# Second linear attention of a two-layer graph network: queries node by node, denominators as row factors, output product from fp16 halves

## The chip, the cores and the metric

The kernel runs on one core of a Trainium2 chip. The metric is the time of one execution on the device in microseconds (us), the median of several runs. Below, PE is TensorE, DVE VectorE, ACT ScalarE, POOL GpSimd and SP SyncE.

## The reference, cut to what matters

The whole computation is two layers on a graph of 1250 nodes with 512 features. Each adds a graph network and a linear attention over all nodes to x, and then an expert network. The part that is changed is the linear attention of the second layer:

```python
def _L1_mix_ref(x, W_qkv, W_proj, b_proj):       # x is [1, 1250, 512]
    H = 8; E = 64; scale = E ** (-0.5)
    qkv = (x @ W_qkv.T).reshape(B, N, 3, H, E)
    q_ = jax.nn.relu(q) + scale
    k_ = jax.nn.relu(k) + scale
    kv = jnp.einsum('bnhe,bnhf->bhef', k_, v)
    k_sum = jnp.sum(k_, axis=1)
    z = 1.0 / (jnp.einsum('bnhe,bhe->bnh', q_, k_sum) + 1e-6)
    out = jnp.einsum('bnhe,bhef->bnhf', q_, kv) * z[..., None]
    return out.reshape(B, N, C) @ W_proj.T + b_proj

xn = _layernorm(x, axis=-1)
x = x + _L1_gnn_ref(xn, ...) + _L1_mix_ref(xn[None], ...)[0]
```

## The kernel before, in words

The kernel runs stage after stage, each a block with its own instruction streams, hand-written in order for each engine; semaphores order the engines within a block, and a barrier stands between blocks. The nodes lie in 10 tiles of 125 rows (P = 125, T = 10); "node" below often means such a tile. X is the running sum [125, 10, 512]. `xn16` is the transposed normalised input as two fp16 halves, high and low, [128, 2, 4, 1250].

The second attention stands between the edge pass for values and `node_output`, the last part of the graph network. `linear_attention` builds it from the class `LinearAttention`, which the first layer uses too. With `call` 1 and `elu` false it does this:

- ACT and DVE turn the weights of keys, values and queries into fp16 halves (`Halves.high` on ACT, `Halves.low` on DVE, lines 161 and 165). `product3` (line 145) makes a product with 3 fp16 matmuls for each of 4 blocks: high by high, high by low, low by high.
- The loop over nodes: keys into one PSUM bank, values into another, 12 matmuls of 512 columns each; DVE makes relu(k) + scale (line 525), ACT copies v (line 611), DVE adds the bias to X (line 530), and PE adds keys by values to `kvp` in fp32 (line 650, 4 head pairs, each 128x129, the 129th column being the sum of keys). A matmul on fp32 operands stands as two records in the trace.
- Queries: 20 products (4 blocks of features by 5 groups of 250 nodes), features on the partitions, so no transpose is needed; DVE adds relu and scale (line 560). After the first four, PE turns the masked kv matrices (line 713) and multiplies them by the output weights (M, line 719), with copies on ACT (lines 620, 623).
- Denominators: for 5 groups of 250 nodes an fp32 product with 8 columns of key sums (line 728), DVE adds the small constant (line 572) and takes reciprocals on 8 partitions x 250 (line 574).
- Spread: 20 fp32 products with a selection matrix put each head's reciprocal on its 64 feature rows (line 737), and DVE multiplies the queries by it (line 579).
- Output: for each of 10 nodes 4 fp32 matmuls of the scaled queries by M (line 744), and DVE adds the result to X (line 583).

Beside it, ACT and DVE prepare the weights of `node_output`: `centre_ahead` (line 1459 and on) in passes 4 and 5 of the loop, the 8 blocks of W1 in passes 6 to 9, the 4 blocks of W2 in the query part. SP issues the loads of these weights when the block starts.

## Time and profile before

| | us |
|---|---|
| median of 3 runs | 2490.96 (2486.75 to 2492.01) |
| profiled execution | 2488.13 |
| its span | 2486.4 |
| busy PE, DVE, ACT, POOL | 2291.2, 1911.9, 1445.0, 1124.1 |
| granted PE clock, mean of the span | 0.957 |

All times of rows are from the start of the span. A busy PE is a PE that has a matmul in flight; the records of one engine overlap a little, so that sums of durations are above busy time. The granted clock of 1.00 stands for 2.4 GHz and 0.50 for 1.2 GHz.

### The profile page before, as it was taken

The page shows a single profiled execution, that of the slowest core. Times are in us where ns is not written, and L with a number is a line of the kernel's source. Part 1 is how long each engine was busy: PE and PEld are TensorE (multiplying, and loading weights), DVE is VectorE, ACT ScalarE, POOL GpSimd, SP SyncE. Part 2 cuts the span into 40 slices and gives each one's busy share as a digit, 9 for nine tenths or more (in the row PEclk, how much of TensorE's full clock was granted, in tenths as well). Part 3 has the DMA queues.
Part 4 walks back from the last instruction along what each step waited for, and adds up shares of the span by engine and source line. Part 5 has one row for each costly group of instructions (what it writes and reads, how often), then busy time and mean ns, then how long its engine had stood idle before and what let it go on. Part 6 is the DMA issues. An engine that isn't in the chain of part 4 may idle for free. (4 is left out here: it accounts for less than half of the span.)

```text
span 2486.4 us, 39768 instructions
## 1 busy us (share of the span) xinstructions
PE 2291.2 (92%) x11098; PEld 1472.2 (59%) x11098; DVE 1911.9 (77%) x4486; ACT 1445.0 (58%) x3890; POOL 1124.1 (45%) x897
## 2 busy tenths in 40 slices
PE   5999898979799999999997999999999998998767
PEld 3574344645466666666664666666666665745534
DVE  6464564855589999999997999999999984538774
ACT  1120222412488888888887888888888972100621
POOL 6777340000266666666654666666666640021000
PEclk9998899989799999999998999999999998998988
DMA  8000122042365555555544555444444422022001
GB/s 257 2 2 1 24 64 88 14 81 75 89 160 161 159 158 160 158 158 158 158 132 115 112 112 114 100 96 95 97 94 96 97 52 64 1 29 55 0 1 42
DMA packets 281710, 225.96 MB, mean 91 GB/s; under 512 B 181349, under 2 KB 225123, under 8 KB 281625
## 3 DMA queue, kind: packets, MB, share of 16 engines
q0 software_dynamic: 157760, 135.99, 21.7%
q1 hardware_dynamic: 121802, 82.53, 14.5%
q10 hardware_dynamic: 2063, 6.40, 0.8%
q8 instruction: 41, 0.67, 0.1%
q14 instruction: 44, 0.36, 0.1%
HBM read 203.63 MB, written 62.11 MB: 107 GB/s over the span
## 5 line engine op out<-in xcount | busy, mean ns | idle before, releaser
L2049 PE MATMUL pey<-W2Ev,erT 128*125 128x512 f16 x2040 | 468.4, 379 | 0.0
L2049 PE MATMUL pey<-W2Ek,erT 128*125 128x512 f16 x2040 | 468.3, 379 | 0.0
L1780 POOL DMA_INDIRECT hg<-hidden_k,srci x170 | 212.9, 1252 | 361.3 <-POOLq L84 307.7
L2049 PEld LDWEIGHTS pey<-W2Ek,erT 128*125 128x125 f16 x2040 | 272.8, 136 | 136.4 <-issue 0.2
L2049 PEld LDWEIGHTS pey<-W2Ev,erT 128*125 128x125 f16 x2040 | 272.3, 136 | 136.1 <-DVE erT L1820 0.2
L1780 POOL DMA_INDIRECT hg<-hidden_v,srci x170 | 209.6, 1233 | 238.3 <-DVE ehs L1809 225.1
L1809 DVE TENSOR_TENSOR ehs<-peh,hg 125x512 f32<-125x512 f32 x340 | 235.2, 692 | 81.1 <-PE peh L2031 72.8
L1961 ACT ACTIVATE esq<-ehs 125x512 f32<-125x512 f32 x340 | 214.2, 630 | 138.2 <-DVE ehs L1809 138.0
L1787 POOL DMA_INDIRECT eqg<-queries,dsti x170 | 206.0, 1212 | 161.8 <-DVE logits L1852 160.6
L1793 POOL DMA_INDIRECT aggregate<-etot,scati x170 | 232.2, 1366 | 69.8 <-issue 52.0
L1972 ACT ACTIVATE er<-pet,edge_bek,edge_gk 128x125 f32<-128x125 f32 x680 | 250.8, 447 | 0.3 <-PE pet L2039 0.3
L1972 ACT ACTIVATE er<-pet,edge_bev,edge_gv 128x125 f32<-128x125 f32 x680 | 250.9, 448 | 0.1
L247 POOL DMA_INDIRECT counts<-cnum,cidx x170 | 205.3, 1208 | 65.0 <-issue 51.2
L1820 DVE TENSOR_TENSOR erT<-er,erT 128x500 f16<-128x500 f32 x340 | 227.5, 669 | 0.0
L1978 ACT ACTIVATE erT<-er 128x500 f16<-128x500 f32 x340 | 210.9, 620 | 10.8
L1832 DVE TENSOR_SCALAR exh<-ehs,ers 125x512 f32<-125x512 f32 x340 | 206.7, 608 | 0.6
L2039 PE MATMUL pet<-ident,exh 125*128 125x125 f32 x1360 | 203.1, 271 | 0.0
L2039 PEld LDWEIGHTS pet<-ident,exh 125*128 125x128 f32 x1360 | 170.3, 142 | 53.4 <-issue 1.8
L1894 DVE SCALAR_TENSOR_TENSOR ewv<-pey,logits 125x512 f32<-125x512 f32 x170 | 114.6, 674 | 3.3 <-PE pey L2049 3.0
L1840 DVE TENSOR_TENSOR eprod<-pey,eqg 125x512 f32<-125x512 f32 x170 | 114.2, 672 | 2.5 <-PE pey L2049 2.5
L1915 DVE TENSOR_TENSOR ewp<-ewv,ewp 125x512 f16<-125x512 f32 x170 | 115.4, 679 | 0.1
L1847 DVE TENSOR_REDUCE ered<-eprod 125x16 f32<-125x512 f32 x170 | 115.4, 679 | 0.1
(447 smaller groups left out, 4083.7 us busy)
## 6 DMA issues: line engine op xcount, KB each, us to landing
ef<-in_edge_attr SPq DMA_DIRECT2D x340, 64.0 KB, 4.4
edr<-in_dst SPq DMA_DIRECT2D x170, 61.0 KB
counts<-shared ACTq DMA_DIRECT2D x1, 3750.0 KB, 12.9
aggregate<-shared SPq DMA_DIRECT2D x1, 2937.0 KB, 20.2
shared<-counts SPq DMA_DIRECT2D x10, 273.4 KB
counts<-cnum,cidx POOLq DMA_INDIRECT x170, 2.6
hg<-hidden_k,srci POOLq DMA_INDIRECT x170, 5.6
eqg<-queries,dsti POOLq DMA_INDIRECT x170, 5.4
```

Of the source, the lines that this page charges most:

```text
L247: g.indirect_dma_start(out=self.cnt[:, :], out_offset=bass.IndirectOffsetOnAxis(ap=self.cidx[:, c:c + 1], axis=0), in_=self.cnum16[:, c:c ...
L1780: g.indirect_dma_start(out=hg[:, u % RB, :], out_offset=None, in_=tab[mode][:, :], in_offset=bass.IndirectOffsetOnAxis(ap=env.srci[:, c:c ...
L1787: g.indirect_dma_start(out=qg[:, x % RB, :], out_offset=None, in_=tab["q"][:, :], in_offset=bass.IndirectOffsetOnAxis(ap=env.dsti[:, x:x + ...
L1793: g.indirect_dma_start(out=agg[:, :], out_offset=bass.IndirectOffsetOnAxis(ap=env.scati[:, x:x + 1], axis=0), in_=tot[:, x % RB, :], in_of ...
L1809: dve.tensor_tensor(hs[:, u % 2, :], pe_h[u % 2][0:P, :], hg[:, u % RB, :], ALU.add).then_inc(f["hs"], 1)
L1820: dve.tensor_tensor(rT[:, u % RB, 1, :], r32[:, u % RB, :], rT[:, u % RB, 0, :], ALU.subtract).then_inc(f["r_lo"], 1)
L1832: dve.tensor_scalar(xh[:, u % 2, :], hs[:, u % 2, :], rs[:, u:u + 1], None, ALU.mult).then_inc(f["xh"], 1)
L1961: act.activation(sq[:, :], hs[:, u % 2, :], ACT.Square, accum_out=ssq[:, u:u + 1]).then_inc(f["sq"], 1)
L1972: last = act.activation(r32[:, u % RB, sl(k)], pt[u % 2][:, sl(k)], ACT.Relu, scale=G[:, k:k + 1], bias=BE[:, k:k + 1])
L1978: act.activation(rT[:, u % RB, 0, :], r32[:, u % RB, :], ACT.Copy).then_inc(f["r_hi"], 1)
L2039: last = pe.transpose(pt[u % 2][:, sl(k)], xh[:, u % 2, sl(k, 128)], env.ident[0:P, 0:P])
L2049: last = pe.matmul(py[u % 2][0:P, :], rT[:, u % RB, r, sl(k)], W2[:, w2, k, :], start=(k == 0 and r == w2), stop=(k == KC - 1 and r == 1))
```

## The change

The second layer gets a class of its own, `SecondAttention`; `linear_attention` becomes `second_attention`. `LinearAttention` stays in the file for the first layer.

- The queries are made in the loop of keys and values, two passes behind, with nodes on the partitions (125x512, like keys and values), from 12 matmuls each. Their weights become halves ahead of the loop instead of in its fourth pass. All eight PSUM banks are used: two each for keys, values, queries and kv.
- Denominators: DVE writes the key sums of each head pair as 128x125 factors (`kb`); PE multiplies them by the identity, so that every partition of `q_ps[0]` holds the key sums of all 512 features; ACT copies them (`row`). For each node DVE multiplies q by this row, adds up over the 64 features of each head, takes the reciprocal of 8 values for each row and multiplies q by it (`scale_q`, five instructions, each waiting for the one before).
- Output: PE transposes the scaled queries (4 for each node), ACT writes the high fp16 half, DVE the low one; M is kept as two fp16 halves (ACT high, DVE low); the product is `product3`, 12 fp16 matmuls. DVE adds it to X, with the factor that undoes the scales.
- The halves of W2 for the next stage are made in the output loop instead of in the query part.

The diff, with `...` where lines are left out:

```diff
--- before.py
+++ after.py
@@ -745,17 +745,202 @@
             last.then_inc(s["mix_y_ps"], 1)
 
 
-def linear_attention(env, call, w, elu, ahead):
+class SecondAttention:
+
+    QZ, MS = 4096.0, 1.0 / 64
+
+    def __init__(self, env, w, ahead, carved, banks):
+        self.env, self.w, self.ahead, self.split = env, w, ahead, w.halves_of
...
+        self.qz, self.qT = carved("lqz", [P, 2, D]), carved("lqT", [128, 2, 2, KC * P], F16)
+        self.SCALE = 64 ** -0.5 * UP
+
+
+    def dve(self, dve):
+        s, X, BO, ahead = self.s, self.env.X, self.w.bias, self.ahead
+        for k in range(KC):
+            for n in "kv":
+                self.split[n].low(dve, k)
+        dve.memset(self.v[:, :, :, :], 1.0).then_inc(s["ones"], 1)
+        dve.memset(self.on[:, :], 1.0).then_inc(s["ones"], 1)
+        for k in range(KC):
+            self.split["q"].low(dve, k)
+        for t in range(T + 2):
+            if t < T:
+                u = t % 2
+                dve.wait_ge(s["k_ps"], t + 1)
+                if t >= 2:
+                    dve.wait_ge(s["kv"], t - 1)
+                dve.tensor_scalar(self.kf[:, u, :], self.k_ps[u][0:P, :], 0.0, self.SCALE, ALU.max, ALU.add).then_inc(s["kf"], 1)
+                if t == 0:
+                    dve.wait_ge(self.env.sem("mix_other_weights"), 64 * 2)
+                dve.tensor_tensor(X[:, t, :], X[:, t, :], BO[:, :], ALU.add).then_inc(s["xb"], 1)
+            if t >= 2:
+                dve.wait_ge(s["q_ps"], t - 1)
+                dve.tensor_scalar(self.q[:, t - 2, :], self.q_ps[t % 2][0:P, :], 0.0, self.SCALE, ALU.max, ALU.add).then_inc(s["q"], 1)
+            if 4 <= t < 4 + len(ahead.to_centre):
+                centre_ahead(dve, ahead, t - 4)
+            if 6 <= t < T:
+                for k in range(2 * t - 12, 2 * t - 10):
+                    ahead.W1.low(dve, k)
+        dve.wait_ge(s["kv"], T)
+        dve.wait_ge(s["ones"], 2)
+        for j in range(KC):
+            kv = self.kv_of(j, 129)
+            dve.tensor_scalar(self.kb[:, j, :], self.on[:, :], kv[:, 128:129], None, ALU.mult).then_inc(s["ksum"], 1)
+            dve.tensor_tensor(self.kvbd[:, j, :], kv[:, 0:128], self.env.bd[:, :], ALU.mult).then_inc(s["kvbd"], 1)
+        dve.wait_ge(s["q"], T)
+        dve.wait_ge(s["row"], 1)
+        for i in range(T + 2):
+            if i < T:
+                self.scale_q(dve, i)
+            if i == 0:
+                for j in range(KC):
+                    dve.wait_ge(s["m_hi"], j + 1)
+                    dve.scalar_tensor_tensor(self.M[:, 1, j, :], self.kvp[j % 2][:, :], self.MS / UP, self.M[:, 0, j, :],
+                                             ALU.mult, ALU.subtract).then_inc(s["m"], 1)
+            if 1 <= i <= T:
+                t = i - 1
+                dve.wait_ge(s["t_hi"], t + 1)
+                dve.tensor_tensor(self.qT[:, t % 2, 1, :], self.k_ps[t % 2][:, 0:KC * P], self.qT[:, t % 2, 0, :], ALU.subtract)\
+                   .then_inc(s["t_lo"], 1)
+            if 2 <= i < 2 + KC:
+                ahead.W2.low(dve, i - 2)
+            if i >= 2:
+                t = i - 2
+                dve.wait_ge(s["y"], t + 1)
+                dve.wait_ge(s["xb"], t + 1)
+                dve.scalar_tensor_tensor(X[:, t, :], self.v_ps[t % 2][0:P, :], 1.0 / (self.QZ * self.MS), X[:, t, :], ALU.mult, ALU.add)\
+                   .then_inc(s["x"], 1)
+
+    def scale_q(self, dve, t):
+        s, q, z = self.s, self.q[:, t, :], self.z[:, t, :]
+        if t:
+            dve.wait_ge(s["sum"], t)
+        dve.tensor_tensor(self.prod[:, :], q, self.row[:, :], ALU.mult).then_inc(s["prod"], 1)
+        dve.wait_ge(s["prod"], t + 1)
+        dve.tensor_reduce(self.sum[:, t, :], self.prod[:, :].rearrange("p (h d) -> p h d", h=NE), AX.X, ALU.add).then_inc(s["sum"], 1)
+        dve.wait_ge(s["sum"], t + 1)
+        dve.tensor_scalar(z, self.sum[:, t, :], 1.0 / (self.QZ * UP), 1e-6 * UP / self.QZ, ALU.mult, ALU.add).then_inc(s["den"], 1)
+        dve.wait_ge(s["den"], t + 1)
+        dve.reciprocal(z, z).then_inc(s["z"], 1)
+        dve.wait_ge(s["z"], t + 1)
+        if t >= 2:
+            dve.wait_ge(s["turned"], t - 1)
+        dve.tensor_tensor(self.qz[:, t % 2, :].rearrange("p (h d) -> p h d", h=NE), q.rearrange("p (h d) -> p h d", h=NE),
+                          z.unsqueeze(2).to_broadcast([P, NE, D // NE]), ALU.mult).then_inc(s["qz"], 1)
+
+    def act(self, act):
+        s, ahead = self.s, self.ahead
+        act.wait_ge(self.env.sem("mix_kv_weights"), 16 * 3)
+        for k in range(KC):
+            for n in "kv":
+                self.split[n].high(act, k)
+        act.wait_ge(self.env.sem("mix_other_weights"), 64 * 2)
+        for k in range(KC):
+            self.split["q"].high(act, k)
+        act.wait_ge(s["ones"], 1)
+        for t in range(T):
+            u = t % 2
+            if t >= 6:
+                act.wait_ge(ahead.centred, 3 * len(ahead.to_centre))
+                for k in range(2 * t - 12, 2 * t - 10):
+                    ahead.W1.high(act, k)
+            act.wait_ge(s["v_ps"], t + 1)
+            if t >= 2:
+                act.wait_ge(s["kv"], t - 1)
+            act.activation(self.v[:, u, :, 0:128], self.v_ps[u][0:P, :].rearrange("p (j m) -> p j m", j=KC), ACT.Copy, scale=1.0 / UP)\
+               .then_inc(s["v"], 1)
+        act.wait_ge(s["row_ps"], 1)
+        act.activation(self.row[:, :], self.q_ps[0][0:P, :], ACT.Copy).then_inc(s["row"], 1)
+        for j in range(KC):
+            act.wait_ge(s["kvT_ps"], j // 2 * 2 + 2)
+            act.activation(self.kvT[:, j, :], self.kv_of(j, 128), ACT.Copy).then_inc(s["kvT"], 1)
+        for j in range(KC):
+            act.wait_ge(s["m_ps"], j + 1)
+            act.activation(self.M[:, 0, j, :], self.kvp[j % 2][:, :], ACT.Copy, scale=self.MS / UP).then_inc(s["m_hi"], 1)
+        for t in range(T):
+            act.wait_ge(s["turned"], t + 1)
+            if t >= 2:
+                act.wait_ge(s["y"], t - 1)
+            act.activation(self.qT[:, t % 2, 0, :], self.k_ps[t % 2][:, 0:KC * P], ACT.Copy).then_inc(s["t_hi"], 1)
+            if t < KC:
+                ahead.W2.high(act, t)
+
+    def pe(self, pe):
+        s, env, split = self.s, self.env, self.split
+        rows_of = lambda t: lambda r, k: env.xn16[:, r, k, sl(t)]
+        pe.wait_ge(split["k"].lo, KC)
+        for t in range(T + 2):
+            if t < T:
+                if t >= 2:
+                    pe.wait_ge(s["kf"], t - 1)
+                product3(pe, self.k_ps[t % 2][0:P, :], rows_of(t), split["k"].part(), KC).then_inc(s["k_ps"], 1)
+                if t == 0:
+                    pe.wait_ge(split["v"].lo, KC)
+                if t >= 2:
+                    pe.wait_ge(s["v"], t - 1)
+                product3(pe, self.v_ps[t % 2][0:P, :], rows_of(t), split["v"].part(), KC).then_inc(s["v_ps"], 1)
+            if t >= 2:
+                if t == 2:
+                    pe.wait_ge(split["q"].lo, KC)
+                if t >= 4:
+                    pe.wait_ge(s["q"], t - 3)
+                product3(pe, self.q_ps[t % 2][0:P, :], rows_of(t - 2), split["q"].part(), KC).then_inc(s["q_ps"], 1)
+            if 1 <= t <= T:
+                pe.wait_ge(s["kf"], t)
+                pe.wait_ge(s["v"], t)
+                for j in range(KC):
+                    last = pe.matmul(self.kv_of(j, 129), self.kf[:, (t - 1) % 2, sl(j, 128)], self.v[:, (t - 1) % 2, j, 0:129],
+                                     start=(t == 1 and j % 2 == 0), stop=(t == T and j % 2 == 1))
+                last.then_inc(s["kv"], 1)
+        pe.wait_ge(s["q"], T)
+        pe.wait_ge(s["ksum"], KC)
+        for j in range(KC):
+            last = pe.matmul(self.q_ps[0][0:P, sl(j, 128)], self.kb[:, j, :], env.ident[:, :], start=(j == 0), stop=(j == KC - 1))
+        last.then_inc(s["row_ps"], 1)
+        pe.wait_ge(s["kvbd"], KC)
+        for j in range(KC):
+            pe.transpose(self.kv_of(j, 128), self.kvbd[:, j, :], env.ident[:, :]).then_inc(s["kvT_ps"], 1)
+        pe.wait_ge(env.sem("mix_other_weights"), 64 * 2)
+        for j in range(KC):
+            pe.wait_ge(s["kvT"], 2 * (j % 2) + 2)
+            if j >= 2:
+                pe.wait_ge(s["m"], j - 1)
+            pe.matmul(self.kvp[j % 2][:, :], self.kvT[:, j, :], self.w.out[:, j, :], start=True, stop=True).then_inc(s["m_ps"], 1)
+        for i in range(T + 1):
+            if i < T:
+                pe.wait_ge(s["qz"], i + 1)
+                if i >= 2:
+                    pe.wait_ge(s["t_lo"], i - 1)
+                for k in range(KC):
+                    last = pe.transpose(self.k_ps[i % 2][:, sl(k)], self.qz[:, i % 2, sl(k, 128)], env.ident[0:P, 0:P])
+                last.then_inc(s["turned"], 1)
+            if i >= 1:
+                t = i - 1
+                pe.wait_ge(s["t_lo"], t + 1)
+                if t == 0:
+                    pe.wait_ge(s["m"], KC)
+                if t >= 2:
+                    pe.wait_ge(s["x"], t - 1)
+                product3(pe, self.v_ps[t % 2][0:P, :], lambda r, k: self.qT[:, t % 2, r, sl(k)], lambda r, k: self.M[:, r, k, :], KC)\
+                    .then_inc(s["y"], 1)
+
+
+def second_attention(env, w, ahead):
 
     env.stage += 1
     with ExitStack() as ctx:
-        mix = LinearAttention(env, call, w, elu, carved, env.banks(ctx, "ring", 4), env.banks(ctx, "kvp", 2), None, ahead)
+        mix = SecondAttention(env, w, ahead, lambda n, shape, dt=F32: env.sb(ctx, n, shape, dt), lambda n, count: env.banks(ctx, n, count))
         with env.nc.Block() as block:
             @block.sync
             def _(sp):
@@ -763,9 +948,7 @@
 
             @block.vector
             def _(dve):
-                mix.dve_k(dve)
-                mix.dve_q(dve)
-                mix.dve_out(dve)
+                mix.dve(dve)
 
             @block.scalar
             def _(act):
@@ -2429,7 +2612,7 @@
             env.retire("edge_")
             with ExitStack() as right:
                 out_w = out_weights(env, right, L1)
-                linear_attention(env, 1, mix_w, False, out_w)
+                second_attention(env, mix_w, out_w)
                 left.close()
                 ffn_w = expert_weights(env, left, a["L1_ffn_Wr"], a["L1_ffn_W1"], None, a["L1_ffn_b1"], a["L1_ffn_W2"], a["L1_ffn_b2"],
                                        "left")
```

## Rows read from the trace of the kernel before

**Rows 1.** The page, busy time, share of the span and instructions of each engine.

```profile
PE 2291.2 (92%) x11098; PEld 1472.2 (59%) x11098; DVE 1911.9 (77%) x4486; ACT 1445.0 (58%) x3890; POOL 1124.1 (45%) x897
```

**Rows 2.** Windows: width; PE, PEld, DVE, ACT, POOL busy (records); PE clock; DMA share; GB/s.

```profile
2066.00:2124.00 58.00, 58.00 (x308) 40.30 (x307) 29.56 (x45) 13.14 (x22) 0.00 (x0) 1.00 0.08 20
2124.00:2155.00 31.00, 30.27 (x256) 25.15 (x254) 12.05 (x32) 5.58 (x12) 0.00 (x0) 1.00 0.01 2
2155.00:2163.00 8.00, 7.90 (x38) 3.39 (x39) 5.95 (x7) 0.00 (x0) 0.00 (x0) 1.00 0.00 0
2163.00:2181.00 18.00, 15.53 (x44) 11.35 (x41) 11.92 (x25) 0.00 (x0) 0.00 (x0) 0.65 0.00 0
2181.00:2218.00 37.00, 36.74 (x80) 15.73 (x80) 6.30 (x10) 0.00 (x0) 0.00 (x0) 0.94 0.00 0
```

**Rows 3.** Groups by line, 2060 to 2219: busy us, mean ns, idle before, releaser.

```profile
L145 PE MATMUL ring<-mixv_w,xnT 128*125 128x512 f16 x120 | 27.5, 379 | 0.0
...
L145 PE MATMUL ring<-xnT,mixq_w 128*128 128x250 f16 x240 | 25.9, 269 | 0.0
...
L574 DVE RECIPROCAL mix<-mix 8x250 f32<-8x250 f32 x5 | 8.5, 1703 | 0.2
```

**Rows 4.** Timeline, start, us, engine, line: keys, values and the stage's last addition.

```profile
2060.73 5.35 PE L145 MATMUL ring<-mixk_w,xnT 128*125 128x512 f16 x12 [13.62 <-DVE mixk_w L165]
...
2074.59 2.75 PE L145 MATMUL ring<-mixk_w,xnT 128*125 128x512 f16 x12
...
2117.11 2.75 PE L145 MATMUL ring<-mixk_w,xnT 128*125 128x512 f16 x12
...
2119.70 2.75 PE L145 MATMUL ring<-mixv_w,xnT 128*125 128x512 f16 x12
...
2217.90 0.69 DVE L583 TENSOR_TENSOR X<-X,ring 125x512 f32<-125x512 f32 x1 [2.74 <-PE ring L744]
```

**Rows 5.** Timeline from masking kv to the spread of the denominators.

```profile
2124.41 0.29 DVE L547 TENSOR_TENSOR mix<-kvp,bd 128x128 f32<-128x128 f32 x1 [1.22 <-PE kvp L650]
...
2129.75 0.78 ACT L620 ACTIVATE mix<-kvp 128x128 f32<-128x128 f32 x4 [6.65 <-PE kvp L713]
2130.24 3.86 PE L719 MATMUL kvp<-mixWO_w,mix 128*128 128x512 f32 x8 [0.32 <-ACT mix L620]
...
2131.41 0.60 ACT L623 ACTIVATE mix<-kvp 128x512 f32<-128x512 f32 x1 [0.88 <-PE kvp L719]
...
2167.59 12.95 PE L737 MATMUL ring<-mix,sel 8*128 8x250 f32 x32 [2.01 <-DVE mix L579]
```

**Rows 6.** Windows of the node network in the stage that follows.

```profile
2314.00:2318.00 4.00, 0.90 (x8) 0.67 (x7) 1.47 (x4) 3.46 (x9) 0.00 (x0) 0.64 0.00 0
2318.00:2322.00 4.00, 3.57 (x11) 2.39 (x12) 2.25 (x5) 3.94 (x10) 0.00 (x0) 0.51 0.00 0
...
2326.00:2350.00 24.00, 20.29 (x111) 13.56 (x110) 23.25 (x52) 17.91 (x45) 0.00 (x0) 1.00 0.00 1
```

**Rows 7.** Timeline of that node network: PE and DVE of one node.

```profile
2330.14 0.65 PE L1446 MATMUL opt<-ident,XN 125*128 125x125 f32 x4 [0.73 <-DVE XN L1432]
...
2330.59 0.68 DVE L165 SCALAR_TENSOR_TENSOR W_w<-W_w 128x512 f16<-128x512 f32 x1
2330.62 2.75 PE L145 MATMUL opy<-oW_w,oaT 128*125 128x512 f16 x12
...
2331.19 0.68 DVE L2276 SCALAR_TENSOR_TENSOR X<-opy,X 125x512 f32<-125x512 f32 x1
2331.91 0.69 DVE L410 BATCH_NORM_STATS2 ln_st<-X 125x6 f32<-125x512 f32 x1
...
2332.64 0.18 DVE L412 BATCH_NORM_AGGREGATE ln_mv<-ln_st 125x2 f32<-125x6 f32 x1
```

**Rows 8.** Groups by line: reductions of 512 (page) and of 4096 values.

```profile
L1847 DVE TENSOR_REDUCE ered<-eprod 125x16 f32<-125x512 f32 x170 | 115.4, 679 | 0.1
...
L1459 DVE TENSOR_REDUCE om_w<-oW_w 128x8 f32<-128x4096 f32 x1 | 4.4, 4414 | 0.0
```

More of the change, by code:

```diff
@@ L745, in pe, with kv_of @@
             last.then_inc(s["mix_y_ps"], 1)
-def linear_attention(env, call, w, elu, ahead):
+class SecondAttention:
+    QZ, MS = 4096.0, 1.0 / 64
+    def __init__(self, env, w, ahead, carved, banks):
+        self.env, self.w, self.ahead, self.split = env, w, ahead, w.halves_of
+        self.s = {n: env.sem("lin_" + n) for n in ("k_ps", "v_ps", "q_ps", "kf", "v", "q", "ones", "xb", "kv", "kvbd", "ksum", "kvT_ps", "kvT",
+                                                   "row_ps", "row", "m_ps", "m_hi", "m", "prod", "sum", "den", "z", "qz", "turned", "t_hi",
+                                                   "t_lo", "y", "x")}
+        self.k_ps, self.v_ps, self.q_ps, self.kvp = (banks(n, 2) for n in ("lk", "lv", "lq", "lkv"))
+        self.kf, self.v, self.q = carved("lkf", [P, 2, D]), carved("lvv", [P, 2, KC, 130]), carved("lqq", [P, T, D])
+        self.on, self.kb, self.kvbd = carved("lon", [128, P]), carved("lkb", [128, KC, P]), carved("lkvbd", [128, KC, 128])
+        self.kvT, self.M, self.row = carved("lkvT", [128, KC, 128]), carved("lM", [128, 2, KC, D], F16), carved("lrow", [P, D])
+        self.prod, self.sum, self.z = carved("lprod", [P, D]), carved("lsum", [P, T, NE]), carved("lz", [P, T, NE])
+        self.qz, self.qT = carved("lqz", [P, 2, D]), carved("lqT", [128, 2, 2, KC * P], F16)
+        self.SCALE = 64 ** -0.5 * UP
+    def kv_of(self, j, n):
+        return self.kvp[j // 2][:, j % 2 * 256:j % 2 * 256 + n]
+    def dve(self, dve):
[164 more added lines that the diff above has]
+                    .then_inc(s["y"], 1)
@@ L750, in linear_attention @@
+def second_attention(env, w, ahead):
     env.stage += 1
     with ExitStack() as ctx:
-        place = [0]
-        def carved(shape):
-            place[0] += 1
-            return env.sb(ctx, f"mix{place[0]}", shape)
-        mix = LinearAttention(env, call, w, elu, carved, env.banks(ctx, "ring", 4), env.banks(ctx, "kvp", 2), None, ahead)
+        mix = SecondAttention(env, w, ahead, lambda n, shape, dt=F32: env.sb(ctx, n, shape, dt), lambda n, count: env.banks(ctx, n, count))
         with env.nc.Block() as block:
```

## The prediction, made before the changed kernel was run

> **What bounds the kernel now.** I read the page first: TensorE is busy for 92% of the span [rows 1], so its idle time is not a large pool and work taken from it counts wherever it is the last to finish. Then the windows cut at the borders of the second attention's parts, 2066 to 2218 us [rows 2]: the loop over keys and values (58 us), the queries (31), the denominators (8), their spread over the head rows and the scaling (18), and the output product (37). In the first, second and last TensorE is busy for all or nearly all of the time at the granted clock 1.00, 1.00 and 0.94, while DVE has 29.6, 12.1 and 6.3 us of work: TensorE is the bound. In the fourth the granted clock is 0.65 and its 11.9 us of DVE stand in turns with TensorE; a 2.01 us hole in TensorE stands ahead of it [rows 5]. The last holds the fp32 output product, 36.7 us in 80 records [rows 2]; the groups by line show 27.5 us for values in fp16 halves, as much again for keys (their first group is slower), and 25.9 us for queries [rows 3]. The stage begins on TensorE at 2060.73 and its last instruction, the tenth addition to X, ends at 2217.90 + 0.69 = 2218.6 [rows 4]. The next stage starts behind a barrier, so what the last addition gains is handed on whole.
>
> The profiled execution took 2488.13 us (span 2486.4, 1.7 us around it); the median of the three runs is 2490.96, 2.8 us more. I work in the clock of the profile and add the 2.8 at the end.
>
> **Part 1, queries into the loop.** 20 products of 128x250 go, 10 of 125x512 come, each of 12 matmuls. Columns: 240 x 250 = 60,000 against 120 x 512 = 61,440, so the work on TensorE is the same to 2%. The first two nodes' keys and values are as before, to the key product that starts at 2074.59. From there seven passes of before take 2117.11 - 2074.59 = 42.5 us, 6.07 each; keys to values is 2119.70 - 2117.11 = 2.59 start to start, so the 8 kv records of a pass are 6.07 - 2 x 2.59 = 0.89 [rows 4]. A new pass with a query product is 8.66. Eight of them: 69.3, to 2143.9; then query, kv, query: 2.59 + 0.89 + 2.59, to 2150.0, and 0.16 until the last result is there (2.75 of one group less 2.59): 2150.1. Does a wait come in? DVE has per pass three operations of 0.69 (2.1 us) in 8.66, and once the centring of the next stage's weights, a reduction of 4.4 us [rows 8] and eight scalings of at most 0.69, together under 10 us: the next product that waits for a DVE result behind it is kv of the following pass, more than 10 us on, so TensorE does not feel it. The conversion of the query weights (4 on ACT, 4 on DVE, some 2.9 us with their turn-taking) moves ahead of the first keys: DVE is free from 2062.4, and the first key result comes at 2060.73 + 5.35 = 2066.1 [rows 4], so 0.9 us of cover is left; if it were gone, it would cost at most the 2.9.
>
> **Part 2, the handover from the loop to the output.** Now everything waits in a line. DVE turns the last query (0.7, to 2150.8), then makes four factor tiles and four masked products: the 128x128 operation of before is 0.29, two in succession some 0.2 apart [rows 5], so 8 x 0.2 = 1.6 (between 1.0 and 2.3), to 2152.4. The row of key sums is 8 records like those of kv, 0.89 + 0.2, to 2153.5; ACT copies it (0.60 as for 512 columns [rows 5]), to 2154.1. Scaling of node 0: product and reduction 0.72 each (0.68 for a reduction of 512 values [rows 8]; the dependent successor of a 0.68 operation starts 0.72 behind it [rows 7]), two operations on 125x8, scaled product 0.69. No row shows a reciprocal on 8 values: 0.18 for an aggregate of 125x2 [rows 7] and 1.70 for one on 250 values [rows 3] are the ends. It has 8 values, near the low end: 0.2 for each. (At 1.70 the loop would be 15 us longer; the width of 8 against 250 excludes more than some 0.3.) Sum 2.4, to 2156.6. Beside it ACT copies kvT (0.78) and TensorE makes M, four products of 0.86 plus 0.60 of ACT each [rows 5]. Its second half waits for DVE's low halves, which stand behind the scaling of node 0. At full clock the four low halves are done at 2160.3; with TensorE at 1.2 GHz its four products cost 1.7 each and they are done at 2162.8. TensorE is idle for 2.2 us and then works in scraps: that is the pattern in which the clock fell at 2167 [rows 5, 2], and again at 2314 to 2318, where the window's clock is 0.64 [rows 6]. But M itself is 3.4 us of dense work. I take the middle, 2161.5. DVE then starts on node 1.
>
> **Part 3, the output loop.** It takes the place of the denominators (8), the spread (18) and the fp32 product (37 us). TensorE per node: four transposes, 0.48 from the first to the product behind them at full clock, then 2.59 [rows 7, 4]: 3.1 us with gaps. DVE per node: scaling 2.4 as above (1.44 + 0.4 + 0.61, the last followed by an independent operation, which starts 0.60 behind one of 0.68 [rows 7]), low half of the transposed query 0.60 (like that of a weight block), addition to X 0.61: 3.66 us. DVE is the new bound, by 0.5 us a node. The order of waits agrees: the product of node t starts 3.1 us into DVE's pass and its result is there 2.3 us into the next, where DVE asks for it at 3.0; 0.7 us of slack. Four conversions of W2 come between, 0.61 each, moved here from the query part, where they were hidden; here they cost 2.4 in all. From node 1: 9 x 3.66 + 2.4 = 35.4, to 2196.9; last low half 0.6, product 2.75, X 0.7: 2201.0. If the clock is low at the first product, it takes 5.2 instead of 2.6 and the recovery costs some 2.6; in half the cases this holds, so 1.3 to 1.5 more: 2202.5.
>
> That is 2218.6 - 2202.5 = 16.1 us earlier. The split of the sum: queries 0 (the loop is longer by what the part had), handover about 12 us (2150.1 to 2162) against the 4.6 of kvT and M before, and 40.5 us against 63.5. Profiled: 2488.1 - 16.1 = 2472.0. Median: 2474.9, written 2475.
>
> **A rule against the change.** In the one stage that is built like the new loop, the node network at 2326 to 2350 us, DVE is busy for 23.25 of 24 us, TensorE for 20.29 with holes between its groups of 12, one of 0.73 us ahead of a group that runs at full rate [rows 7], and the granted clock is 1.00 [rows 6]. The Trainium skill (TensorE: Matmul & The Clock Gate, A second HAM failure mode: psum-queue depth-cycling) says that short idles between groups of matmuls, with results cycling through PSUM banks, make the clock swing between its two rates. By this case's row the loop stays at 2.4 GHz and the sum stands; by that rule it would be the slower rival below.
>
> **Rivals.**
> (a) The clock does not fall at the handover. For it: 3.4 us of dense M in the middle, and the loop of the node network. Against: the falls at 2167 and 2316. Then the low halves of M end at 2160.3 and nothing is lost at the first product: X ends at 2200.3, 18.3 us earlier: 2472.7.
> (b) The output loop runs by the latency of its chain (DVE, TensorE, ACT, DVE) and not by DVE's work, or the clock is low for two or three products. 0.7 us of slack is thin, and ACT's conversion of W2 stands ahead of its copy of the transposed query, waiting for DVE, in the first four nodes. At 0.5 us a node, 5 us, with a second low product 2.6: 2482.
> (c) Slower. After the handover the clock stays at 1.2 GHz: for 13 us of the spread TensorE was busy without a hole and the granted clock was near a half [rows 2, 5]. Then a node costs TensorE 2 x (0.48 + 2.59) = 6.1 us and up to 6.3 with its waits: ten are 63 from 2163.5, and X ends at 2226.5 + 0.9: 8.8 us later, 2500. It decides from 5.5 us a node. Against: those records had 8 rows of 128, and the same clock came back within 5 us of the fp32 product (its window has 0.94); at 2318 to 2322 it was 0.51 and then 1.00 [rows 2, 6].
> (d) The gain is not handed on: the next stage waits for a transfer. Against: its first instruction on each engine starts behind the barrier, and its own loads too. No change: 2490.
>
> **How the numbers follow.** Forecast 0.55, (a) 0.20, (b) 0.17, (c) 0.04, (d) 0.04. Around each I allow 2 us for the repeat of the runs (2486.75 to 2492.01). Low end 2469: (a) less 2, with factor tiles at 1.0 us and not 1.6, and half a microsecond less for M. High end 2484: (b) plus 2. A measurement of this kernel tells 0.2%, 5 us, from no change. Faster by more: forecast, (a), (b) = 0.92; same 0.04 from (d), slower 0.04 from (c).
>
> **What would show it.** The first output product with 512 columns in fp16 starts at 2165 to 2168, and the last addition to X ends at 2200 to 2206. The key, value and query products have no hole from 2066 to 2150, and windows there show clock 1.00. In the output part DVE is busy for over 90% and TensorE for 80 to 88%, at a granted clock of 1.00 but for its first 5 us. The operations on 125x8 have 0.15 to 0.25 us. Wrong would be: a pass of the first loop over 8.8 us, passes of the output loop over 4.1 us, a granted clock near 0.5 after 2175, or a next stage that takes longer than before from its first instruction on.

## The result

| | before | changed |
|---|---|---|
| median of 4 runs, us | 2488.86 (2486.18 to 2492.01) | 2472.70 (2471.37 to 2473.26) |
| ratio, 95% interval | | 0.9935 (0.9919 to 0.9950) |
| span of the profiled execution, us | 2486.4 | 2471.1 |
| mean granted clock | 0.957 | 0.958 |

The change takes 16.2 us off the median; 16.1 were forecast. (The four runs of before are the three of the forecast and one more beside the changed kernel.)

The page of the changed kernel, busy time of each engine, against [rows 1]:

```profile
PE 2270.1 (92%) x10986; PEld 1458.9 (59%) x10986; DVE 1925.7 (78%) x4510; ACT 1451.9 (59%) x3901; POOL 1125.4 (46%) x897
```

TensorE has 21.1 us less to do, DVE 13.8 us more. The stage, from the first weight conversion on ACT to the last addition to X, ran from 2055.71 to 2218.59 (162.9 us) and now runs from 2056.67 to 2202.40 (145.7 us): 17.1 us. It began 1.0 us later, and what follows it took 0.9 us longer (267.8 and 268.7 us to the end of the span), which are differences of two executions in stages that no edit touches. 17.1 - 1.0 - 0.9 is the span's 15.3 but for rounding.

Windows of the changed kernel, columns as in [rows 2]:

```profile
2066.00:2145.00 79.00, 79.00 (x403) 53.32 (x402) 31.76 (x50) 10.18 (x18) 0.00 (x0) 1.00 0.07 18
2145.00:2155.00 10.00, 7.44 (x40) 5.27 (x39) 4.57 (x13) 1.68 (x6) 0.00 (x0) 0.91 0.00 0
2155.00:2165.00 10.00, 6.03 (x17) 2.84 (x16) 7.71 (x15) 3.38 (x6) 0.00 (x0) 0.84 0.01 2
2165.00:2170.00 5.00, 5.00 (x23) 3.12 (x22) 4.36 (x10) 1.80 (x3) 0.00 (x0) 0.82 0.01 3
2170.00:2200.00 30.00, 26.25 (x126) 15.34 (x124) 27.26 (x53) 5.15 (x9) 0.00 (x0) 1.00 0.00 1
```

The key loop, now with the queries in it, is full on TensorE at clock 1.00, as the loop and the query part were. In the two windows of the handover TensorE is busy for 7.4 and 6.0 of 10 us and the granted clock is below 1. From 2170 on DVE is busy for 27.3 of 30 us (part of the waits of the last two nodes included) and TensorE for 26.3, at 1.00.

The handover of the changed kernel in its timeline (start, us, engine, line, idle before):

```profile
2147.14 2.75 PE L145 MATMUL lq<-mixq_w,xnT 128*125 128x512 f16 x12
...
2149.93 0.69 DVE L789 TENSOR_SCALAR lqq<-lq 125x512 f32<-125x512 f32 x1 [2.79 <-PE lq L145]
...
2152.16 1.11 PE L909 MATMUL lq<-ident,lkb 128*125 128x128 f32 x8 [2.26 <-DVE lkb L799]
...
2154.00 0.69 DVE L829 TENSOR_TENSOR lprod<-lqq,lrow 125x512 f32<-125x512 f32 x1 [1.79 <-ACT lrow L864]
...
2154.38 3.05 PE L919 MATMUL lkv<-mixWO_w,lkvT 128*128 128x512 f32 x4 [0.30 <-ACT lkvT L867]
...
2155.65 0.20 DVE L835 RECIPROCAL lz<-lz 125x8 f32<-125x8 f32 x1
...
2157.93 2.10 PE L919 MATMUL lkv<-mixWO_w,lkvT 128*128 128x512 f32 x4 [0.50 <-DVE lM L809]
...
2161.31 0.68 DVE L829 TENSOR_TENSOR lprod<-lqq,lrow 125x512 f32<-125x512 f32 x1
...
2164.82 3.75 PE L145 MATMUL lv<-lM,lqT 128*125 128x512 f16 x12
```

The last query product starts at 2147.14 and DVE turns its result at 2149.93. TensorE waits 2.26 us for the factor tiles, DVE multiplies by the row of key sums from 2154.00 and is free for node 1 at 2161.31, 11.4 us after it took the last query. The first output product takes 3.75 us and not 2.75.

The steady part of the output loop and its end:

```profile
2185.72 0.68 DVE L829 TENSOR_TENSOR lprod<-lqq,lrow 125x512 f32<-125x512 f32 x1
...
2189.39 0.68 DVE L829 TENSOR_TENSOR lprod<-lqq,lrow 125x512 f32<-125x512 f32 x1
...
2196.28 5.39 PE L145 MATMUL lv<-lM,lqT 128*125 128x512 f16 x24
...
2196.99 0.68 DVE L814 TENSOR_TENSOR lqT<-lk,lqT 128x500 f16<-128x500 f32 x1 [0.17 <-ACT lqT L875]
...
2201.71 0.69 DVE L822 SCALAR_TENSOR_TENSOR X<-lv,X 125x512 f32<-125x512 f32 x1 [1.90 <-PE lv L145]
```

```profile
L835 DVE RECIPROCAL lz<-lz 125x8 f32<-125x8 f32 x10 | 2.0, 203 | 0.3
```

A node takes 2189.39 - 2185.72 = 3.67 us. The reciprocal on 8 values takes 0.203.

One thing beside the change moved between the executions. The first key group, on a slow TensorE, took 5.35 us before [rows 4]; in the changed kernel the clock rose earlier:

```profile
2061.69 4.14 PE L145 MATMUL lk<-mixk_w,xnT 128*125 128x512 f16 x12 [13.61 <-DVE mixk_w L165]
```

The granted clock of 2063.70 to 2065.80 is 0.83 there; before, of 2062.70 to 2064.70, as long after the start, it is 0.50. In all ten kernels below the group took 5.33 to 5.38 us. So below, beside each stage time, stands the stage less its first key group: before 157.5, changed 141.6, a difference of 15.9 us. That is what the change did; 1.2 of the 17.1 are this accident.

### The profile page after: what moved, and what is told of

Read it like the earlier page. It is cut to its first block and busy times, and to the rows that moved or that the text cites. A ratio compares the mean times of both kernels' runs of the same rounds, so it can differ in the third digit from the quotient of the medians.

```text
span 2471.1 us, 39581 instructions
## 1 busy us (share of the span) xinstructions
PE 2270.1 (92%) x10986; PEld 1458.9 (59%) x10986; DVE 1925.7 (78%) x4510; ACT 1451.9 (59%) x3901; POOL 1125.4 (46%) x897
```

## The experiments

Theory: TensorE bounded most of the old stage; in the new one the output loop is bound by DVE, with TensorE 0.6 us a node to spare, and between the loops a line of waits leaves TensorE idle. Rivals: the fewer passes of the fp16 product made the gain; or the new loop runs by the latency of its chain. All timed in 3 rounds beside the kernel before; ratios are to that.

| kernel | median, us | ratio, 95% interval | stage, us | less first key group |
|---|---|---|---|---|
| before | 2488.86 | | 162.9 | 157.5 |
| changed | 2472.70 | 0.9935 (0.9919 to 0.9950) | 145.7 | 141.6 |
| e1, fp32 output product | 2471.76 | 0.9928 (0.9912 to 0.9945) | 143.1 | 137.7 |
| e2, before with fp16 output product | 2484.58 | 0.9979 (0.9970 to 0.9989) | 157.6 | 152.2 |
| e3, W2 in the key loop | 2471.37 | 0.9929 (0.9913 to 0.9946) | 144.9 | 139.5 |
| e4, two more matmuls a node | 2474.47 | 0.9936 (0.9917 to 0.9956) | 147.1 | 141.7 |
| e5, factor tiles early | 2470.67 | 0.9926 (0.9910 to 0.9943) | 144.1 | 138.8 |
| e6, queries between the outputs | 2456.54 | 0.9867 (0.9851 to 0.9884) | 132.2 | 126.8 |
| e7, TensorE kept busy | 2471.23 | 0.9927 (0.9911 to 0.9944) | 145.7 | 140.3 |
| e8, one product on GpSimd | 2475.77 | 0.9942 (0.9926 to 0.9959) | 146.8 | 141.5 |
| e9, e6 with fp32 output product | 2465.62 | 0.9907 (0.9889 to 0.9925) | 138.7 | 133.3 |
| e10, queries in one block | 2474.98 | 0.9942 (0.9925 to 0.9958) | 146.7 | 141.4 |

Differences of 1 to 3 us between the kernels lie within the intervals of the ratios; for those the stage's own trace is the evidence, one execution each. The expectations of e1, e3 to e5, e7 and e8 reckon from the changed kernel's whole stage, 145.7, with its fast first group; to hold a stage of the table against their ranges, take 1.2 us off it.

**e1, the output product in fp32.**

```diff
-                dve.tensor_tensor(self.qT[:, t % 2, 1, :], self.k_ps[t % 2][:, 0:KC * P], self.qT[:, t % 2, 0, :], ALU.subtract)
-                    dve.scalar_tensor_tensor(self.M[:, 1, j, :], ...)
-                product3(pe, self.v_ps[t % 2][0:P, :], ..., KC).then_inc(s["y"], 1)
+                for k in range(KC):
+                    last = pe.matmul(self.v_ps[t % 2][0:P, :], self.qT[:, t % 2, sl(k)], self.M[:, k, :], start=(k == 0), stop=(k == KC - 1))
```

> The changed kernel with the output product in fp32: ACT copies the turned queries whole, M stays fp32, four fp32 matmuls per node (8 records of 0.43 us, 3.43) in place of twelve fp16 ones (2.59); DVE makes no low halves, neither of M nor of the queries. The stage, from the first conversion on ACT to the last addition to X, took 162.9 us before and 145.7 after. My theory (the output loop of the changed kernel is bound by DVE, 3.67 us a node, TensorE has 0.6 us to spare): now TensorE is the bound with 0.5 + 3.43 = 3.9 to 4.0 a node, +3 us in the loop, but the four low halves of M are gone from the handover, -3 to -4.5; stage 142 to 148 us, median within 3 us of the changed kernel's. Rival (the gain came from TensorE's fewer passes in the output product): the 40 x 0.215 = 8.6 us come back, stage 153 to 155, median 2481.

Its handover and its last addition, and a pass of its output loop, from the timeline, and the window:

```profile
2154.20 0.69 DVE L789 TENSOR_SCALAR lqq<-lq 125x512 f32<-125x512 f32 x1 [2.79 <-PE lq L145]
...
2160.76 0.68 DVE L819 TENSOR_TENSOR lprod<-lqq,lrow 125x512 f32<-125x512 f32 x1
...
2171.18 0.59 PE L916 MATMUL lk<-ident,lqz 125*128 125x125 f32 x4
2171.61 3.60 PE L926 MATMUL lv<-lM,lqT 128*125 128x512 f32 x8
2175.04 0.59 PE L916 MATMUL lk<-ident,lqz 125*128 125x125 f32 x4
...
2201.86 0.69 DVE L812 SCALAR_TENSOR_TENSOR X<-lv,X 125x512 f32<-125x512 f32 x1 [2.74 <-PE lv L926]
```

```profile
2170.00:2195.00 25.00, 25.00 (x81) 12.33 (x80) 21.18 (x41) 4.57 (x9) 0.00 (x0) 1.00 0.00 0
```

TensorE goes from node to node in 2175.04 - 2171.18 = 3.86 us without a hole and DVE is busy for 21.2 of 25: the bound has changed engines and costs 0.2 us a node. The pass shown has a conversion of W2 in it and takes no longer than 3.86 us: these conversions, 2.4 us of DVE, now lie under TensorE's work. So from node 1 to the end of the last addition it is 41.8 us against the changed kernel's 41.1. The handover is 4.8 us shorter (DVE is at node 1 6.6 us behind its last query), since no low half of M stands in it; 0.7 of this is M, which ran slowly in the changed kernel's execution and stands in its line (e7). Together 3.9 us less stage, and a median that can't be told from the changed kernel's. The rival, +8 us, is refuted: the fp16 product brings 0.7 us in the output part and costs more than that in the handover.

**e2, the kernel before with the fp16 product alone.** Scaled queries (ACT high, DVE low, in the place of the key and value weights) and M as halves, `product3` for the output.

```diff
+                act.activation(self.q16[0][:, j, sl(m, NB)], self.qT[:, j, sl(m, NB)], ACT.Copy, scale=4096.0 * UP)
+                dve.scalar_tensor_tensor(self.q16[1][:, j, sl(m, NB)], qT[:, j, sl(m, NB)], 4096.0 * UP, self.q16[0][:, j, sl(m, NB)],
+                                         ALU.mult, ALU.subtract)
+                product3(pe, ring[t % 4][0:P, :], lambda r, k: self.q16[r][:, k, sl(t)], lambda r, k: self.M16[:, r, k, :], KC)
```

> The kernel before with nothing changed but the output product: scaled queries and M as two fp16 halves (ACT high, DVE low), twelve fp16 matmuls per node. If TensorE's work is what the output product costs there: 36.7 us of product become 26 to 28, less what DVE's 20 added low halves of 128x250 cost in the spread (its unit is 0.83 us with 0.42 of DVE, so they should fit, with 1 to 3 us at the end); stage 162.9 - 7 to - 9 = 154 to 156, median 2480 to 2483. Rival (the spread becomes DVE's bound and eats it): stage 160 to 163, no change of the median.

The start of its output product, and the window of it:

```profile
2182.43 1.08 PE L145 MATMUL ring<-mix,mixk_w 128*125 128x512 f16 x2 [1.59 <-DVE mixv_w L595]
```

```profile
2180.00:2212.00 32.00, 29.78 (x123) 17.78 (x121) 8.90 (x16) 0.90 (x3) 0.00 (x0) 0.87 0.00 1
```

5.3 us less stage: less than the 7 to 9 expected, and more than the rival's 0 to 3. From the first output product to the stage's end it is 29.7 us in place of 37.5, 7.8 less, and the product starts 2.5 us later in the stage than before (2182.43 - 2054.58 against 2181.05 - 2055.71), because the last low halves stand in a line behind the spread. So in the old structure, where TensorE was the bound, the same halves are worth 5 us.

**e3, the W2 conversions in the key loop.**

```diff
             if 6 <= t < T:
                 for k in range(2 * t - 12, 2 * t - 10):
                     ahead.W1.low(dve, k)
+                ahead.W2.low(dve, t - 6)
...
-            if 2 <= i < 2 + KC:
-                ahead.W2.low(dve, i - 2)
```

> The changed kernel with the four conversions of W2 (ACT high, DVE low) moved from the output loop into passes 6 to 9 of the key loop, where TensorE covers them. Theory (DVE bounds the output loop): 4 x 0.61 = 2.4 us less, stage 143.3, and all nodes of the output loop take 3.67 us. Rival (a chain of latencies bounds it): the first nodes take as long as before, 0 to 0.5 us less.

2.1 us less (141.6 to 139.5), for 2.4 expected. Where the other 0.3 went is to be seen at its first output product, on a slow TensorE, which DVE now waits for longer (idle in brackets):

```profile
2162.94 4.49 PE L145 MATMUL lv<-lM,lqT 128*125 128x512 f16 x12
...
2167.47 0.69 DVE L821 SCALAR_TENSOR_TENSOR X<-lv,X 125x512 f32<-125x512 f32 x1 [1.50 <-PE lv L145]
```

In the changed kernel DVE waited 0.47 us there, 1.0 less; M's first products, at full clock here, give 0.75 back. Without these two it is 2.4: work taken from DVE shortens the loop by its own length, as in a loop bound by DVE.

**e4, two more matmuls a node.**

```diff
+                for r in range(2):
+                    pe.matmul(self.q_ps[1][0:P, :], self.qT[:, t % 2, 0, sl(r)], self.M[:, 0, r, :], start=True, stop=True)
```

> The changed kernel with two more fp16 matmuls of 512 columns per node behind the output product, into a bank that nobody reads: 0.43 us more of TensorE a node. Theory (DVE bounds the loop, TensorE has 0.6 us a node to spare): stage 145.7 to 146.6. Rival (TensorE or the chain through it bounds the loop): +0.43 a node, 4.3 us, stage 150.

Two nodes of its loop, and the window:

```profile
2186.14 0.68 DVE L829 TENSOR_TENSOR lprod<-lqq,lrow 125x512 f32<-125x512 f32 x1
...
2189.81 0.68 DVE L829 TENSOR_TENSOR lprod<-lqq,lrow 125x512 f32<-125x512 f32 x1
```

```profile
2170.00:2195.00 25.00, 23.88 (x117) 14.57 (x116) 24.10 (x48) 5.03 (x9) 0.00 (x0) 1.00 0.00 1
```

3.67 us a node, as before; TensorE's busy time rises to 23.9 of 25 us. The stage is 147.1, above the range as it was written, but by its first key group; less that it is 141.7 against 141.6. TensorE had the time to spare.

**e5, the factor tiles ahead of the last query.** The eight DVE instructions move ahead of its conversion in the loop's last pass.

```diff
+            if t == T + 1:
+                self.factors(dve)
             if t >= 2:
                 dve.wait_ge(s["q_ps"], t - 1)
```

> The changed kernel with the factor tiles and the masked kv (DVE, 8 instructions of 0.28 us, 1.6 together) ahead of DVE's conversion of the last query, while TensorE is still at that query's product. Theory (the handover is one line of waits, of which these are 2.2 us): TensorE's row of key sums follows the last query product without the hole of 2.26 us; stage 145.7 - 2.2 = 143.5. Rival (the clock falls at another place, or M is the end of the line): 0 to 1 us less.

```profile
2145.90 2.75 PE L145 MATMUL lq<-mixq_w,xnT 128*125 128x512 f16 x12
...
2148.49 1.04 PE L914 MATMUL lq<-ident,lkb 128*125 128x128 f32 x8
...
2156.82 0.68 DVE L834 TENSOR_TENSOR lprod<-lqq,lrow 125x512 f32<-125x512 f32 x1
```

The rows, of its timeline, show the row of key sums directly behind the last query product (2148.49 - 2145.90 = 2.59) and DVE at node 1 at 2156.82, 10.9 us behind the start of that product; in the changed kernel 14.2. The stage is 2.8 us shorter for 2.2 expected; M's first products ran at full clock here (0.75), and the first addition to X waited 0.4 longer for its product. The handover is on the path.

**e6, the query products between the output products.** Keys and values alone in the loop; then query 0, row, turned kv, query 1, half of M, query 2, the other half, query 3; and for each node:

```diff
+        for t in range(T):
+            if t + 1 < T:
+                turn(t + 1)
+            pe.wait_ge(s["t_lo"], t + 1)
...
+            product3(pe, self.v_ps[t % 2][0:P, :], lambda r, k: self.qT[:, t % 2, r, sl(k)], lambda r, k: self.M[:, r, k, :], KC)
+            if t + 4 < T:
+                query(t + 4)
```

> The changed kernel with the query products taken out of the key loop again and set behind it, between the steps of the output: query 0, row of key sums, turned kv, query 1, M, query 2, M, query 3, and then for each node transposes, output product, the query four nodes on. All instructions are the same ones. Theory (the handover of 11.4 us leaves TensorE idle, and the output loop leaves it 0.6 us a node): TensorE has from the end of the key loop 25.9 (queries) + 0.9 + 0.5 + 3.4 + 4.8 + 25.9 = 61.4 us of work, DVE some 50, so the stage is 68.5 to the loop's end + 61.4 + 1 to 4 = 131 to 134 us, median 2458 to 2461. Rival (waits between the engines in the mixed loop take it back): stage 138 to 146.

One step of its loop on TensorE, and two windows:

```profile
2150.41 0.59 PE L919 MATMUL lk<-ident,lqz 125*128 125x125 f32 x4
2150.84 2.75 PE L145 MATMUL lv<-lM,lqT 128*125 128x512 f16 x12
2153.43 2.75 PE L145 MATMUL lq<-mixq_w,xnT 128*125 128x512 f16 x12
2156.03 0.59 PE L919 MATMUL lk<-ident,lqz 125*128 125x125 f32 x4
```

```profile
2125.00:2140.00 15.00, 15.00 (x73) 9.71 (x72) 11.02 (x22) 4.83 (x12) 0.00 (x0) 1.00 0.00 0
2140.00:2175.00 35.00, 35.00 (x176) 23.09 (x174) 28.48 (x54) 5.82 (x10) 0.00 (x0) 1.00 0.00 1
```

TensorE is busy for 15 of 15 and 35 of 35 us at clock 1.00, right through what was the handover; a step is 5.62 us (0.43 + 2.59 + 2.60), and DVE has 28.5 of 35. The stage falls by 14.8 us, to 126.8, and the median to 2456.5, 16.2 below the changed kernel and 33.4 below the kernel before, which took 2489.94 beside it. The instructions are those of the changed kernel; only their order is another, and the row of key sums goes through another bank. It is the version to keep.

**e7, TensorE kept busy in the handover.**

```diff
+        for r in range(8):
+            pe.matmul(self.k_ps[1][0:P, :], env.xn16[:, 0, 0, sl(0)], split["q"].half[:, 0, 0, :], start=True, stop=True)
         pe.wait_ge(s["q"], T)
```

(and twelve more behind the first transposes)

> The changed kernel with 8 fp16 matmuls of 512 columns ahead of the row of key sums and 12 behind the first node's transposes, into banks that nobody reads, to keep TensorE busy in the two holes of the handover. Theory (the fall of the clock costs M and the first output product 1 to 2 us there): granted clock 1.00 from 2066 to 2200, stage 144 to 145. Rival (the handover is bound by DVE and ACT anyway, the low clock is hidden): stage 145.4 to 146.

```profile
2162.92 2.81 PE L145 MATMUL lv<-lM,lqT 128*125 128x512 f16 x12
```

```profile
2155.00:2165.00 10.00, 8.12 (x36) 4.54 (x35) 8.21 (x17) 3.63 (x7) 0.00 (x0) 1.00 0.01 2
2165.00:2170.00 5.00, 4.12 (x23) 2.56 (x22) 4.86 (x10) 1.10 (x2) 0.00 (x0) 1.00 0.01 3
```

The rows, of its timeline and windows, show the first output product at full rate and a clock of 1.00 in the windows that had 0.84 and 0.82. The stage less its key group is 1.3 us shorter: 0.75 in the handover and 0.5 at the first addition to X. (The whole stage, 145.7, lies in the rival's range as it was written; with the changed kernel's first group it would be 144.4, in the theory's.) Not all of this is the added matmuls: e3, e4 and e10, without them, also had M at full clock (1.95 to 1.96 us for each half) and their fall of the clock only behind it, at the first output product, which took 4.49 us; DVE then waited 0.9 us there in e4 and e10. Against those two e7 is 1.1 and 1.4 us shorter. So in these executions the fallen clock costs 1.1 to 1.4 us and no more, whether it falls before M or behind it; the rest of the handover, 10.6 us from DVE's last query to node 1, is the line of waits.

**e8, the product with the key sums on GpSimd.**

```diff
-        dve.tensor_tensor(self.prod[:, :], q, self.row[:, :], ALU.mult).then_inc(s["prod"], 1)
+            g.tensor_tensor(self.prod[:, t % 2, :], self.q[:, t, :], self.row[:, :], ALU.mult).then_inc(s["prod"], 1)
```

> The changed kernel with the product of queries and key sums (one 125x512 instruction a node) on GpSimd in place of DVE. GpSimd's 125x512 additions took 1.1 to 1.3 us before. Theory (DVE bounds the loop): DVE's 3.67 us a node become 2.95, TensorE's 3.1 is the bound, 0.5 a node less: stage 140 to 142. Rival (DVE's instructions get longer beside GpSimd's, as the additions of 125x512 did beside it: 0.71 to 0.76 in place of 0.68): stage 143 to 146.

Two nodes of its timeline, the second one after GpSimd had done its last product, and the first reduction, with GpSimd at work beside it from 2155.14 on:

```profile
2188.70 1.27 POOL L846 TENSOR_TENSOR lprod<-lqq,lrow 125x512 f32<-125x512 f32 x1 [2.41 <-DVE lsum L828]
2189.09 1.42 DVE L836 TENSOR_TENSOR lqz<-lqq,lz 125x512 f32<-125x512 f32 x1
...
2192.76 0.69 DVE L836 TENSOR_TENSOR lqz<-lqq,lz 125x512 f32<-125x512 f32 x1
```

```profile
2156.54 0.69 DVE L828 TENSOR_REDUCE lsum<-lprod 125x8 f32<-125x512 f32 x1 [3.24 <-POOL lprod L846]
```

DVE's scaled product takes 1.42 us while GpSimd works and 0.69 when it doesn't: the 0.72 us that left DVE come back, and the stage is the same (141.5). The last two nodes, without GpSimd beside them, are 0.7 us shorter each, and the handover, with GpSimd's first product and a scaled product of 1.47 us in its line, is 1.0 us longer than e10's. The rival held, by another size than it was given (its range ended at 146; the stage took 146.8, or 145.6 with the changed kernel's first group): the scaled product, with both inputs in SBUF, doubles, while the reduction beside GpSimd keeps its 0.69. The Trainium skill (GPSIMD Engine Reference, 1. Specifications) says that GpSimd shares its SBUF interfaces with VectorE and contends with VectorE instructions that have two SBUF inputs; the trace agrees, with 1.42 against 0.69 us.

**e9, e6 with the fp32 product.** The edit of e1 on e6.

```diff
-            product3(pe, self.v_ps[t % 2][0:P, :], lambda r, k: self.qT[:, t % 2, r, sl(k)], lambda r, k: self.M[:, r, k, :], KC)
+            for k in range(KC):
+                last = pe.matmul(self.v_ps[t % 2][0:P, :], self.qT[:, t % 2, sl(k)], self.M[:, k, :], start=(k == 0), stop=(k == KC - 1))
```

> The kernel of e6_queries_behind with the output product in fp32 as in e1_fp32_out. In e1 the fp32 product cost nothing in median, which I put down to DVE bounding that loop. With the queries set between the output products TensorE is the bound (35.00 us busy of 35), so the same edit must now cost TensorE's 3.43 - 2.59 = 0.84 us a node: stage 132.2 + 8.4 = 140.6, 139.5 to 141.5, median 2464 to 2466. Rival (fp16 halves buy nothing here either, since ACT and DVE pay for them): stage 131 to 134.

```profile
2153.24 0.59 PE L906 MATMUL lk<-ident,lqz 125*128 125x125 f32 x4
2153.67 3.60 PE L948 MATMUL lv<-lM,lqT 128*125 128x512 f32 x8
2157.11 2.75 PE L145 MATMUL lq<-mixq_w,xnT 128*125 128x512 f16 x12
2159.70 0.59 PE L906 MATMUL lk<-ident,lqz 125*128 125x125 f32 x4
...
2182.92 0.59 PE L906 MATMUL lk<-ident,lqz 125*128 125x125 f32 x4
...
2186.79 0.59 PE L906 MATMUL lk<-ident,lqz 125*128 125x125 f32 x4
```

In its timeline a step with a query takes 2159.70 - 2153.24 = 6.46 us, 0.84 more than in e6, as worked out. But from 2182.92 on no query is left, and a node takes 3.87 (2186.79 - 2182.92) against 3.67 in e6, where DVE is the bound again. So the stage is 6.5 us longer (133.3), below the 7.3 to 9.3 expected. The fp16 product is worth 6.5 us here; in the changed kernel its halves cost 3.9.

**e10, the ten query products in one block behind the key loop.** Only the loop's order changes, nothing overlaps with the handover.

```diff
+        for t in range(T):
+            if t >= 2:
+                pe.wait_ge(s["q"], t - 1)
+            product3(pe, self.q_ps[t % 2][0:P, :], rows_of(t), split["q"].part(), KC).then_inc(s["q_ps"], 1)
         pe.wait_ge(s["q"], T)
```

> The changed kernel with the ten query products in one block between the key loop and the handover, not in the loop; handover and output as they are. Theory (the place of the queries alone is worth nothing, TensorE is full in either place): stage 147.0 with a first key group of 5.4 us (145.7 with one of 4.1), within 0.5. Rival (putting them in the loop hid something): 1 us or more longer.

```profile
2124.50 26.07 PE L145 MATMUL lq<-mixq_w,xnT 128*125 128x512 f16 x120
...
2164.45 4.49 PE L145 MATMUL lv<-lM,lqT 128*125 128x512 f16 x12
```

The first row, of its timeline, is the block: 120 matmuls in 26.07 us, without a hole. The second is the slow first output product of e7's comparison. The stage is 141.4 against 141.6: where the queries stand, as long as they fill nobody's wait, is worth nothing by itself.

## Why the prediction held, and where its terms were off

**Queries into the loop, forecast 0.** From the first matmul to the end of the last query product it forecast 89.4 us; the changed kernel took 88.2 with a first group 1.2 us faster, so 89.4. e10 measures the move by itself at 0.2 us (the clock fell later there, which is worth 0.3 us). No wait came in; DVE's 31.8 us in 79 lay under TensorE's work.

**Handover, forecast 2150.1 to 2161.5, 11.4 us.** Measured from DVE's turn of the last query to node 1: 11.4. Its parts: factor tiles and row until DVE's product 4.0 forecast, 4.1 measured; scaling of node 0 2.4, measured 2.6 (the terms of the forecast add up to 2.5, which its 2156.6 has and its "2.4" has not); reciprocal and small operation 0.2 each, measured 0.20 and 0.17. The middle between a fast and a slow TensorE for M describes this one execution: M's first half took 3.05 us (granted clock 0.63 from 2154.38 to 2157.40), its second 2.10 (1.00). That the total met it so closely is luck: in e3, e4, e7 and e10, whose line of waits there is the same, M ran at full clock and the same stretch took 10.6 us, where the forecast's own value for full clock was 10.2.

**Output loop, forecast 3.66 us a node by DVE, plus 2.4 for W2.** Measured 3.67, by e4 not by TensorE, and by e3 with 2.1 us for W2 in all, 2.4 less a longer wait and a faster M. The forecast part from node 1 to the last addition, 41.0 us, was 41.1.

**Two terms in it were off and cancel.** The low clock at the first output product was given 1.3 to 1.5 us; DVE waited 0.47 there (0.9 in e4 and e10), since the slow product lay mostly beside DVE's own work, and e7 has no wait in its place. The tail, last low half to last addition, was worked out as 0.6 + 2.75 + 0.7 = 4.1; it was 2202.40 - 2196.99 = 5.4, because the product of node 8 was still on TensorE when the low half of node 9 was ready, and both had to end (the row 2196.28 with 24 matmuls). The step "the product starts when its low half is there" missed the product in front. (The split of the sum, handover and output 52.5 us against 68.1, adds up to 15.6; the 16.1 is the difference of the two ends.) So the nearness of 16.2 to 16.1 rests in part on errors that cancel. Of the signs it named, one missed by little: the first output product started at 2164.82 and not from 2165 on.

**Rivals.** (a), the clock doesn't fall: it did; its price was put at 2.2 us against the forecast, and e7 measures 1.1 to 1.4. (From its own terms, 2160.3 + 35.4 + 4.1, (a) ends at 2199.8 and its price is 2.7.) (b), latency bounds the loop: refuted by e3 and e4. (c), the clock stays low: the loop ran at 1.00 from 2170 on with TensorE busy for 26.3 of 30 us. The Trainium skill's rule of short idles that make the clock swing (TensorE: Matmul & The Clock Gate, A second HAM failure mode: psum-queue depth-cycling) did not apply to this loop, with holes of 0.3 to 0.9 us a node: the granted clock of its window is 1.00. (d), not handed on: the next stage took 0.9 us longer, not 16.

**What the forecast did not say** is how the 15.9 us come about. It read them as three replaced parts, and the fp16 product as one of them. e1, e2 and e9 show that the worth of the fp16 product depends on what is the bound where it stands: 5.3 us gained where TensorE is (before), 6.5 gained where TensorE is again (e6), and in the changed kernel 0.7 gained in the output part, where DVE is the bound, against some 4 lost in the handover, where M's low halves lengthen the line of waits and nothing fills it. With the place of the queries worth nothing (e10), the gain of the changed kernel is left to the denominators and their spread, 26 us of TensorE and DVE in turns, which became work of DVE beside the output product. That these alone make it was not run by itself and is shown only by what is left over; e1, which has them and not the fp16 product, has 19.8 us less stage than before.

## What to carry to other kernels

When a change moves work from one engine to another, sum both engines for one pass of the new loop; an edit that lightens the engine that is not the bound brings little there (0.7 us for the fp16 product), and what it adds to a line of waits elsewhere can cost more, until the order is mended. Look at what lies between two loops: here a line of waits across three engines took 11.4 us. Work that was already there, the queries, filled it and TensorE's spare time in the output loop when it was spread between their steps, for 14.8 us, nearly as much as the whole change had gained; in one block ahead of them it filled nothing (e10). Do the tail separately: the last item waits for the one in front of it on the same engine.

## What the runs showed of the hardware that was not expected

- A DVE product with both inputs in SBUF (125x512, fp32) takes 1.41 to 1.47 us when it meets a GpSimd product of 1.26 us (also two inputs in SBUF), 0.69 alone; a reduction of 125x512 beside GpSimd keeps its 0.69 (e8).
- The same start of a stage, from the same idle TensorE, had its first group of 12 matmuls in 4.14 us in one execution and in 5.33 to 5.38 in eleven others: 1.2 us between two executions that no edit explains. M's first two products in the handover were slow in the changed kernel (3.05 us) and at full rate in e3, e4, e5, e7, e8 and e10 (1.95 to 1.96), though the code there is the same in e3, e4 and e10. In those three the first output product was the slower one, 4.49 us against 3.75.
